# A quantised feed-forward stage: rows turned two batches later, one rounding pass on GpSimd

### Which function is being tuned?

```python
def bitlinear158(x, w):
    xn = simple_rms_norm(x)                       # x / ||x|| * sqrt(d), by row
    xq = ste(xn, activation_quant(xn))            # round(x * 127 / max|x|), by row
    wq = ste(w, weight_quant(w))                  # weights -1, 0, 1
    return jnp.einsum('bsi,oi->bso', xq, wq)
h = jax.nn.gelu(bitlinear158(x, w1), approximate=False)   # 256 -> 1024
h = jax.nn.gelu(h, approximate=False)
return bitlinear158(h, w2)                                # 1024 -> 256
...
x = x + _L1_ffn_ref(_layernorm(x, axis=-1), L1_ffn_w1, L1_ffn_w2)
```

### What does the change do?

The second Gelu gets a third buffer. The middle one of the three quantising passes moves to GpSimd for all but the last batch, in place on g2; VectorE takes the maximum of the next batch meanwhile and then does the last pass. ScalarE copies the turned rows of batch b-2, not b-1, and TensorE makes the up product one batch further ahead. VectorE adds the residual of batch b-2, and the multiplication by the weights' scale no longer stands in the chain ahead of the passes.

```diff
-        g2 = view(o, 2048, "p (d f) -> p d f", d=2); o += 2048
+        g2 = view(o, 3072, "p (d f) -> p d f", d=3); o += 3072
...
-        def quant_scales(eng, ch, am, r, sc, f, w_clip):
+        def quant_scales(eng, ch, am, r, sc, f):
             ch.link(eng.tensor_tensor(f, am, r, ALU.mult))
             ch.link(eng.tensor_scalar(f, f, 1e-5, 1.0 / 127.0, ALU.max, ALU.mult))
             ch.link(eng.reciprocal(sc, f))
-            ch.link(eng.tensor_scalar(f, f, w_clip, None, ALU.mult))
-
-        def quantise(eng, ch, dst, src, tmp, r, sc):
-
-            ch.link(eng.tensor_scalar(tmp, src, r, sc, ALU.mult, ALU.mult))
-            ch.link(eng.tensor_scalar(tmp, tmp, MAGIC, MAGIC + 127.0, ALU.add, ALU.min))
-            return eng.tensor_scalar(dst, tmp, -MAGIC, -128.0, ALU.add, ALU.max)
+
+        def rounding(eng, b):
+            return eng.tensor_scalar(g2[:, b % 3], g2[:, b % 3], MAGIC, MAGIC + 127.0, ALU.add, ALU.min)
...
             @block.gpsimd
...
                     eng.tensor_tensor(r2[:, b:b + 1], ss2[:, b:b + 1], neg_half, ALU.pow).then_inc(r2_ready, 1)
+                    if b < NB - 1:
+                        eng.wait_ge(scaled_ready, b + 1)
+                        rounding(eng, b).then_inc(rounded, 1)
...
             @block.vector
...
+                def peak(b):
+                    eng.wait_ge(g2_ready, b + 1)
+                    ch.link(eng.tensor_reduce(am2[:, b:b + 1], g2[:, b % 3], AX.X, ALU.max, apply_absolute_value=True))
+
+                def residual(b):
+                    eng.wait_ge(down_done, b + 1)
+                    eng.scalar_tensor_tensor(x[:, b], ps[:, 7, 0:D], f2[:, b:b + 1], x[:, b], ALU.mult,
+                                             ALU.add).then_inc(x_ready, 1)
+
+                peak(0)
                 for b in range(NB):
-                    d = b % 2
                     one = slice(b, b + 1)
-                    eng.wait_ge(g2_ready, b + 1)
-                    ch.link(eng.tensor_reduce(am2[:, one], g2[:, d], AX.X, ALU.max, apply_absolute_value=True))
                     eng.wait_ge(r2_ready, 2 * b + 2)
-                    quant_scales(eng, ch, am2[:, one], r2[:, one], sc2[:, one], f2[:, one], wcl[:, 1:2])
+                    quant_scales(eng, ch, am2[:, one], r2[:, one], sc2[:, one], f2[:, one])
+                    eng.tensor_scalar(g2[:, b % 3], g2[:, b % 3], r2[:, one], sc2[:, one], ALU.mult,
+                                      ALU.mult).then_inc(scaled_ready, 1)
+                    ch.mark(eng.tensor_scalar(f2[:, one], f2[:, one], wcl[:, 1:2], None, ALU.mult))
+                    if b < NB - 1:
+                        peak(b + 1)
+                    else:
+                        eng.wait_ge(scaled_ready, NB)
+                        rounding(eng, b).then_inc(rounded, 1)
+                        ch.wait()
+                    eng.wait_ge(rounded, b + 1)
                     if b >= 2:
                         eng.wait_ge(gqT_done, b - 1)
-                    quantise(eng, ch, gq[:, d], g2[:, d], g2[:, d], r2[:, one], sc2[:, one]).then_inc(gq_ready, 1)
-                    if b:
-                        eng.wait_ge(down_done, b)
-                        eng.scalar_tensor_tensor(x[:, b - 1], ps[:, 7, 0:D], f2[:, b - 1:b], x[:, b - 1], ALU.mult,
-                                                 ALU.add).then_inc(x_ready, 1)
...
+                    eng.tensor_scalar(gq[:, b % 2], g2[:, b % 3], -MAGIC, -128.0, ALU.add, ALU.max).then_inc(gq_ready, 1)
+                    if b >= 2:
+                        residual(b - 2)
+                residual(NB - 2)
+                residual(NB - 1)
...
             @block.scalar
...
-                    if b >= 2:
-                        eng.wait_ge(gq_ready, b - 1)
-                    eng.activation(g2[:, d], g1[:, d], ACT.Gelu).then_inc(g2_ready, 1)
+                    if b >= 3:
+                        eng.wait_ge(gq_ready, b - 2)
+                    eng.activation(g2[:, b % 3], g1[:, d], ACT.Gelu).then_inc(g2_ready, 1)
...
-                    if b:
-                        inner_turned(b - 1)
+                    if b >= 2:
+                        inner_turned(b - 2)
+                inner_turned(NB - 2)
                 inner_turned(NB - 1)
...
             @block.tensor
...
                 turn(2)
+                up_(1)
                 for b in range(NB):
-                    if b + 1 < NB:
-                        up_(b + 1)
+                    if b + 2 < NB:
+                        up_(b + 2)
                     if b:
                         down(b - 1)
                 down(NB - 1)
```

More of the change, by code:

```diff
@@ L2066, in decoder @@
         hqT_done, hqT_ready, up_done = sem("hqT_done"), sem("hqT_ready"), sem("up_done")
+        scaled_ready, rounded = sem("inner_scaled"), sem("inner_rounded")
         g1_ready, g2_ready, ss2_ready, r2_ready, gq_ready = (sem("g1_ready"), sem("g2_ready"), sem("ss2_ready"),
@@ L2115, in _ @@
                 eng.wait_ge(r1_ready, 4)
-                quant_scales(eng, ch, am1, r1, sc1, f1, wcl[:, 0:1])
+                quant_scales(eng, ch, am1, r1, sc1, f1)
+                ch.link(eng.tensor_scalar(f1, f1, wcl[:, 0:1], None, ALU.mult))
                 for first, end in ((0, 2), (2, NB)):
@@ L2132, in _ @@
                     if b >= 2:
                         eng.wait_ge(gqT_done, b - 1)
-                    quantise(eng, ch, gq[:, d], g2[:, d], g2[:, d], r2[:, one], sc2[:, one]).then_inc(gq_ready, 1)
-                    if b:
-                        eng.wait_ge(down_done, b)
-                        eng.scalar_tensor_tensor(x[:, b - 1], ps[:, 7, 0:D], f2[:, b - 1:b], x[:, b - 1], ALU.mult,
-                                                 ALU.add).then_inc(x_ready, 1)
-                eng.wait_ge(down_done, NB)
@@ L2140, in _ @@
-                eng.scalar_tensor_tensor(x[:, NB - 1], ps[:, 7, 0:D], f2[:, NB - 1:NB], x[:, NB - 1], ALU.mult,
-                                         ALU.add).then_inc(x_ready, 1)
+                    eng.tensor_scalar(gq[:, b % 2], g2[:, b % 3], -MAGIC, -128.0, ALU.add, ALU.max).then_inc(gq_ready, 1)
[3 more added lines that the diff above has]
+                residual(NB - 1)
             @block.scalar
@@ L2166, in _ @@
                     eng.wait_ge(g1_ready, b + 1)
-                    if b >= 2:
-                        eng.wait_ge(gq_ready, b - 1)
-                    eng.activation(g2[:, d], g1[:, d], ACT.Gelu).then_inc(g2_ready, 1)
+                    if b >= 3:
+                        eng.wait_ge(gq_ready, b - 2)
+                    eng.activation(g2[:, b % 3], g1[:, d], ACT.Gelu).then_inc(g2_ready, 1)
                     eng.wait_ge(g2_ready, b + 1)
-                    eng.activation(g1[:, d], g2[:, d], ACT.Square, accum_out=ss2[:, b:b + 1]).then_inc(ss2_ready, 1)
+                    eng.activation(g1[:, d], g2[:, b % 3], ACT.Square, accum_out=ss2[:, b:b + 1]).then_inc(ss2_ready, 1)
                     if b < 2:
                         turned(b + 1)
-                    if b:
-                        inner_turned(b - 1)
+                    if b >= 2:
+                        inner_turned(b - 2)
+                inner_turned(NB - 2)
                 inner_turned(NB - 1)
```

### What did one profiled run look like?

The page is one execution under the profiler, slowest core; times in us unless marked ns, Lnnn a source line. Parts: engine busy times, 40 slices in busy tenths (PEclk is TensorE's granted clock), DMA queues, the critical chain, the costliest instruction groups (busy, mean ns, idle before and its releaser), DMA issues. The chain is left out here.

```text
span 901.4 us, 14567 instructions
## 1 busy us (share of the span) xinstructions
PE 741.1 (82%) x4318; PEld 531.8 (59%) x4321; DVE 705.7 (78%) x1518; ACT 559.4 (62%) x1389; POOL 517.9 (57%) x541
## 2 busy tenths in 40 slices
PE   5899999999999984499999148959999999943465
PEld 3588888888888762377777023335455555532333
DVE  6677788888888875577777437498999999679886
ACT  2545565555556551366666855788998788128385
POOL 2067777777787761355552575626889789423211
PEclk8899999999999997599999569969999999985676
DMA  8635000000001400455545330021222222010000
GB/s 322 222 133 242 2 1 1 8 7 1 8 1 30 178 7 12 158 187 145 150 143 120 87 105 11 4 116 64 101 94 94 93 94 94 6 42 0 1 17 30
DMA packets 29740, 70.53 MB, mean 78 GB/s; under 512 B 5408, under 2 KB 19424, under 8 KB 27360
## 3 DMA queue, kind: packets, MB, share of 16 engines
q1 hardware_dynamic: 25104, 57.15, 17.4%
q0 software_dynamic: 4560, 12.46, 5.6%
HBM read 59.17 MB, written 10.42 MB: 77 GB/s over the span
## 5 line engine op out<-in xcount | busy, mean ns | idle before, releaser
L1867 POOL TENSOR_TENSOR arena<-arena 128x1024 f32<-128x1024 f32 x63 | 148.5, 2383 | 44.7 <-DVE arena L1789 44.7
L1789 DVE TENSOR_TENSOR_SCAN arena<-arena,ps 128x1024 f32<-128x1024 f32 x64 | 143.7, 2277 | 11.8 <-PE ps L1511 7.7
L1532 PE MATMUL ps<-arena 128*128 128x512 f32 x256 | 120.1, 592 | 0.0
L646 PE MATMUL ps<-arena 128*128 128x128 f32 (+1 forms) x768 | 102.2, 284 | 0.9 <-PEq L374 0.9
L1087 POOL DMA_INDIRECT arena<-tokens,arena x63 | 61.6, 978 | 69.2 <-PE ps L1115 51.3
L646 PEld LDWEIGHTS ps<-arena 128*128 128x128 f32 (+1 forms) x768 | 92.7, 195 | 14.2 <-issue 12.6
L851 ACT ACTIVATE arena<-arena 128x128 f32<-128x128 f32 x256 | 99.1, 392 | 0.5 <-DVE arena L775 0.5
L859 ACT ACTIVATE arena<-ps 128x512 f32<-128x512 f32 x64 | 38.3, 598 | 87.5 <-PE ps L665 87.5
L1662 ACT ACTIVATE arena<-arena 128x1016 f32<-128x1016 f32 x64 | 72.7, 1142 | 18.7 <-DVE arena L1789 18.7
L1677 ACT ACTIVATE arena<-arena 128x256 f32<-128x256 f32 x192 | 81.7, 502 | 0.1
L906 POOL TENSOR_TENSOR arena<-arena 128x512 f32<-128x512 f32 x64 | 66.7, 1043 | 20.9 <-DVE arena L781 20.9
(11 more groups left out here) (329 smaller groups left out, 1633.2 us busy)
## 6 DMA issues: line engine op xcount, KB each, us to landing
arena<-c_rows SPq DMA_DIRECT2D x32, 512.0 KB, 3.7
arena<-in_E_gu SPq DMA_DIRECT2D x8, 1024.0 KB, 13.5
expert_out<-arena SPq DMA_DIRECT2D x63, 128.0 KB
arena<-in_E_dn SPq DMA_DIRECT2D x1, 4096.0 KB, 13.2
arena<-in_ctxT SPq DMA_DIRECT2D x2, 1024.0 KB, 6.0
arena<-in_A_o SPq DMA_DIRECT2D x1, 2048.0 KB, 15.8
arena<-in_X_o SPq DMA_DIRECT2D x1, 2048.0 KB, 23.3
arena<-in_F_w SPq DMA_DIRECT2D x2, 1024.0 KB, 9.2
```

The costliest lines, as they stand in the source:

```text
L646: t = eng.matmul(ps[:, i % 2, j * P:(j + 1) * P], L["wq"][0:L["kc"], c, GH * g + j, :], src[0:L["kc"], c, b * P:(b + 1) * P], start=c == 0 ...
L1532: t = eng.matmul(ps[:, 2 * k + r, :], ident, half(hC[s % 4], r), start=False, stop=n == ST - 1)
L1789: eng.tensor_tensor_scan(hst[s % 4], dA[s % 4], psD[s % 2].rearrange("p k m -> p (k m)"), 0.0, ALU.mult, ALU.add).then_inc(h_ready, 1)
L1867: eng.tensor_tensor(hC[s % 4], hst[s % 4], Csb[i % 4], ALU.mult).then_inc(hC_ready, 1)
```

### What were the times without the change?

| what | us |
|---|---|
| three runs | 897.91, 892.92, 895.39 |
| median | 895.39 |
| span of the profiled execution | 901.4 |
| the last stage in it | about 845 to 901.4 |
| starts of VectorE's maxima of batches 2 to 7 (L2129) | 865.67, 871.00, 876.17, 880.82, 885.56, 890.27 |
| one round of ScalarE without waits (copy L2157 at 871.60 to the end of the next L2171) | 4.2 |
| granted TensorE clock in 860 to 865, 870 to 875, 890 to 895 | 0.50, 1.00, 0.50 |
| VectorE busy in 875 to 890, of 15 | 14.19 |

### What did the forecast say?

VectorE was taken to set the last stage's pace, TensorE and ScalarE's ring nearly as long. About 3 us won, less 1 to 1.5 us of tail, gave about 2 us net of 895: 893.4 us, range 889.5 to 898.

### What happened to the run time?

The kernel now needs 1.6% more time.

The changed kernel took 911.79 us (median of four runs, 910.25 to 914.16), the kernel before 894.69 us beside it (892.92 to 897.91): a ratio of 1.016, 95% interval 1.012 to 1.020. The whole interval lies above 1: the change made the kernel slower.

What follows compares the result with a forecast made beforehand.

Steps and rivals of the forecast that it cites:

- the size of the pass: Last stage, GpSimd: the moved rounding pass over 1024 elements was estimated at up to 1.2 us, from 0.60 us for 512.
- the maximum of 1.21 us that it was to hide under: Last stage: GpSimd's pass hides under VectorE's 1.21 us maximum, taking 0.69 us off VectorE's path; its round falls to about 4.0 us.
- ScalarE's 4.2 us without waits: Last stage: ScalarE's round, three functions and a copy, was put at 4.2 us without waits, above VectorE's about 4.0 us.
- The other side: Last stage: GpSimd's pass slows above 2 us beside VectorE, which waits each batch; with longer tail 900 us; slower's chance 0.13.
- The later turn: Last stage: turning two batches back does not shorten the TensorE ring, still over 5 us at the lower clock.
- its 3 us there: Last stage, rounds: about 0.5 us per batch won over six batches, about 3 us.
- 1 to 1.5 us: After the last Gelu: two turns, two copies and two down products in a row give back 1 to 1.5 us.
- the prediction's round of over 5 us at the lower clock: Last stage: TensorE and ScalarE's round between down products, 5.17 us at clock 0.50, stays over 5 us.

### Why was the prediction wrong?

**Main cause.** The rounding pass over 1024 columns takes 3.64 us on GpSimd and 0.69 us on VectorE. With this pass alone put back on VectorE, and everything else of the change kept, the kernel took 897.26 us against 897.12 for the kernel before; with it on GpSimd the change was 1.6% slower. The stage, from its first maximum to its end, went 43.39, 56.59, 43.65 us: before, with the change, with the pass put back.

**The step that failed: the size of the pass.** The prediction said that "GpSimd's one-input pass over 512 elements took 0.60 us, so I estimate up to 1.2 us for 1024: it just fits". The 0.60 us was a copy from fp32 to bf16 with no arithmetic. The pass has two arithmetic operations per element and took three times the estimate. It isn't slow because of its neighbour: with VectorE's maximum held back until the pass was over, it still took 3639 ns. It goes by the work given to it: with one of its two operations it took 2.79 us, with half the columns 2.16 us. Why one operation over 1024 columns takes GpSimd 2.79 us stays open. The trace before had nearer rows, both of earlier stages:

```profile
L1867 POOL TENSOR_TENSOR arena<-arena 128x1024 f32<-128x1024 f32 x63 | 148.5, 2383 | 44.7 <-DVE arena L1789 44.7
...
L1857 POOL TENSOR_SCALAR arena<-arena 128x256 f32<-128x256 f32 x8 | 13.0, 1637 | 0.1
```

The first, one multiplication of two arrays, took 2383 ns for the same 1024 columns. The second, GpSimd's only other wide pass with two operations and one input array, took 1637 ns on average and 1229 at the least, for a quarter of the columns. Either of them lies above the estimate of 1.2 us. The Trainium skill, GPSIMD Engine Reference, section Engine selection, says that a one-input elementwise operation on GpSimd runs at roughly line rate; the measurement differs, at 3.64 us against 0.69 us for the same pass on VectorE.

**A step that was left out: the ring through GpSimd's program.** The prediction set the pass against the maximum of 1.21 us that it was to hide under. But GpSimd also works out 1/rms of the next batch, in order behind the pass, and VectorE can't scale the next batch without it. So pass, 1/rms, scales and scaling form a ring of the pass plus about 3.0 us: 3.63 + 3.0 is the measured round of 6.65; with the shorter passes of 2.79 and 2.16 us the round was 5.79 and 5.17 us. Even at the estimated 1.2 us the ring would be about 4.2 us (an estimate from these), no shorter than ScalarE's 4.2 us without waits. So at that size the missing ring would have cost little; at 3.64 us it handed all of the excess on to the round.

**The other side.** The prediction named a GpSimd pass above 2 us as the way to slower, with 900 us, but laid it to VectorE beside it and gave slower 0.13. The culprit was right. The reason was not, as the pass took the same 3639 ns without VectorE's maximum beside it. And the pass was 1.8 times the 2 us named, so the time was 911.79 us and not 900.

**The later turn.** The change also turns the quantised rows two batches later. The prediction gave that nothing in the rounds ("the turn only moves two batches back"): its 3 us there were all to come from the pass that leaves VectorE. At the end it charged 1 to 1.5 us. Both terms were mis-sized. With the pass back on VectorE the seven rounds were 2.84 us shorter than before all the same, so the third buffer and the new order shortened them; that this is near the forecast 3 us is luck. Of the 2.84 us, 2.66 lie in the first three rounds (15.25 us before, 12.59 then), in which ScalarE made one copy of turned rows and not two; the last four took 19.18 and 19.00 us. Nor did TensorE and ScalarE keep the prediction's round of over 5 us at the lower clock: from the second on, the down products started 4.57 to 4.71 us apart up to the last maximum, at a granted clock of 0.66 to 1.00. The end was 3.10 us longer, over twice the charge: behind the last maximum stood two turns, two copies and three down products in a row, the last two products at 1.89 us each, one product more than the prediction had counted. So the deeper pipeline earned nothing: what the first rounds no longer waited for was done at the end of an eight-batch loop.

**What held.** VectorE's maximum kept its time beside GpSimd's pass (1212 ns before, 1211 after), and ScalarE's functions kept theirs.

### What carries over to other kernels?

Size a pass that moves to another engine from a row of that engine with the same operation and the same number of arithmetic operations, not from a copy, and then close the ring: add everything that stands behind it in that engine's program and that the next round needs. Here the pass could have taken some 1.9 us at most for the rounds to break even (the mean round before, 34.43 / 7 = 4.92, less 3.0 us; an estimate), and it took 3.64. A deeper pipeline over eight batches has to be charged for its tail in the same sum as for its rounds.

### What did the runs show of the hardware that was not expected?

GpSimd was held up beside one of VectorE's passes and not beside another. Its one-column operation ahead of 1/rms (L2102) took 0.24 us in the first batch of the changed kernel and 0.77 us in each of the other seven, where VectorE's last quantising pass (L2152), of 0.7 us, started within 0.03 us of it:

```profile
857.12 0.77 POOL L2102 TENSOR_SCALAR arena<-arena 128x1 f32<-128x1 f32 x1
857.15 0.70 DVE L2152 TENSOR_SCALAR arena<-arena 128x1024 bf16<-128x1024 f32 x1 [2.07 <-POOL arena L2083]
```

It took 0.23 us when VectorE's maximum of 1.22 us ran beside it instead, in the run that held the maximum back until GpSimd's pass was over. The start counts too: with GpSimd's pass back on VectorE there is a batch in which VectorE's last pass started 0.09 us after the one-column operation. That operation took 0.23 us, and the next one of GpSimd 0.90 us, against 0.57 without such a pass beside it. The Trainium skill, GPSIMD Engine Reference, section Key points, says that GpSimd shares its SBUF interfaces with VectorE and contends with VectorE's instructions in a 2-port mode or with two SBUF inputs; that GpSimd is held up beside the wide one-input pass and not beside the maximum agrees with it, if that pass runs in such a mode, which no row here names. In the changed kernel the hold-up put 0.53 us (0.77 less 0.24) on each round of 6.65 us, beside the 3.63 us of the pass.
